# A row recurrence on five engines: the row loop written out

**Profile.** One profiled execution on the slowest core, in us unless ns is written; L12 is line 12 of the kernel. 1 busy time (PEld: TensorE's weight loads), 2 busy tenths in 40 slices (PEclk: granted clock), 3 DMA queues, 4 the chain that ended last, 5 costly groups with the idle time before them and its releaser, 6 DMA issues.

```text
span 1881.3 us, 41791 instructions
## 1 busy us (share of the span) xinstructions
PE 1657.9 (88%) x13820; PEld 1427.1 (76%) x13820; DVE 1234.6 (66%) x4010; ACT 1286.5 (68%) x2242; POOL 1302.5 (69%) x595
## 2 busy tenths in 40 slices
PE   0899999999999999999999999999999999297860
PEld 0788788887878787878787878788787888185650
DVE  5577667676767676767676767767676776396770
ACT  1777777676767676767676777767676777296760
POOL 3788878787878787878788887878787887300110
PEclk9999999999999999999999999999999999698985
DMA  3456656565656565646666565656566654559999
GB/s 120 169 197 214 217 192 215 172 215 197 211 191 218 176 213 183 231 162 216 206 211 212 184 216 184 211 188 216 174 211 211 211 189 144 202 198 250 219 208 198
DMA packets 318253, 374.11 MB, mean 199 GB/s; under 512 B 46480, under 2 KB 268048, under 8 KB 301072
## 3 DMA queue, kind: packets, MB, share of 16 engines
q1 hardware_dynamic: 300432, 336.69, 52.6%
q0 software_dynamic: 16512, 33.55, 9.8%
q10 hardware_dynamic: 1152, 1.45, 0.2%
HBM read 223.75 MB, written 135.32 MB: 191 GB/s over the span
## 4 chain that ended last, share of the span: by engine, by line
PE 83%; DMA 5%; issue 3%; DVE 3%; POOL 1%; ACT 1%; ACTq 0%; DVEq 0%; POOLq 0%; SPq 0%
PE gate_ps L391 54%; PE s_ps L369 18%; PE q_ps L416 4%; PE gate_ps L449 4%; PE p_ps L404 3%; DMA out<-slices 2%; DVE gate_ps L883 1%; DMA wx_scratch<-slices 1%; PE p_ps L449 1%; DMA slices<-wx_scratch 1%; DMA slices<-stats_scratch 0%; POOL slices L654 0%; ACT gate_ps L572 0%; ACT slices L627 0%; DMA slices<-w_ss 0%
## 5 line engine op out<-in xcount | busy, mean ns | idle before, releaser
L391 PE MATMUL gate_ps<-slices 128*128 128x256 f16 x9120 | 1133.5, 276 | 57.4 <-issue 52.0
L391 PEld LDWEIGHTS gate_ps<-slices 128*128 128x128 f16 x9120 | 902.3, 99 | 201.6 <-issue 55.8
L369 PE MATMUL s_ps<-slices 128*128 128x256 f16 x3048 | 425.6, 277 | 42.1 <-POOL slices L689 42.1
L659 POOL TENSOR_TENSOR slices<-slices 128x1024 f32<-128x1024 f32 x128 | 301.6, 2356 | 147.1 <-DMA slices<-stats_scratch 147.1
L583 ACT ACTIVATE gate_ps<-gate_ps,extra 128x512 f32<-128x512 f32 x384 | 286.8, 747 | 132.2 <-PE gate_ps L391 132.2
L369 PEld LDWEIGHTS s_ps<-slices 128*128 128x128 f16 x3048 | 302.9, 99 | 82.1 <-issue 43.0
L661 POOL TENSOR_TENSOR slices<-slices 128x1024 f32<-128x1024 f32 x128 | 301.7, 2357 | 10.0
L654 POOL TENSOR_TENSOR slices<-slices 128x16 f32<-128x16 f32 x67 | 194.3, 2901 | 164.0 <-DVE slices L793 157.0
L572 ACT COPY gate_ps<-s_ps 128x512 f32<-128x512 f32 x512 | 287.7, 562 | 9.1 <-PE s_ps L369 8.9
L809 DVE TENSOR_TENSOR gate_ps<-gate_ps,extra 128x512 f32<-128x512 f32 x128 | 89.5, 700 | 156.6 <-ACT gate_ps L583 156.6
L804 DVE TENSOR_TENSOR extra<-gate_ps,extra 128x512 f32<-128x512 f32 x128 | 88.5, 692 | 119.6 <-ACT gate_ps L583 119.4
(11 more groups left out here) (90 smaller groups left out, 1956.5 us busy)
## 6 DMA issues: line engine op xcount, KB each, us to landing
slices<-stats_scratch SPq DMA_DIRECT2D x128, 1024.0 KB, 4.9
slices<-xt SPq DMA_DIRECT2D x64, 512.0 KB, 7.5
slices<-x SPq DMA_DIRECT2D x64, 512.0 KB, 3.7
out<-slices SPq DMA_DIRECT2D x64, 512.0 KB, 4.8
x_scratch<-slices SPq DMA_DIRECT2D x64, 512.0 KB, 5.7
wx_scratch<-slices SPq DMA_DIRECT2D x128, 256.0 KB, 4.8
out<-slices POOLq DMA_DIRECT2D x8, 4096.0 KB, 45.6
slices<-wx_scratch SPq DMA_DIRECT2D x4, 4096.0 KB, 12.1
```

The source lines that it names most:

```text
L369: last = nc.tensor.matmul(s_ps[k % 2][:, 0:HALF].rearrange("c (j b) -> c j b", b=GB), w, v, start=(n == 0), stop=(n == len(parts) - 1))
L391: last = nc.tensor.matmul(pairs(gate_ps[k][:, :], q), w, v, start=False, stop=(n == len(steps) - 1), skip_group_check=True)
L659: nc.gpsimd.tensor_tensor(normed[ln], shape(src), shape(bc[ln][:, 1, :]), ALU.subtract).then_inc(centred[ln], 1)
```

**Timings so far.**

| what | before |
|---|---|
| median of 3 runs | 1888.55 us (1887.13 to 1888.72) |
| the profiled execution's own time | 1883.04 us |
| its span | 1881.3 us |
| instructions in the span | 41791 |
| PE busy | 1657.9 us (88%) |
| PEld busy | 1427.1 us (76%) |
| DVE busy | 1234.6 us (66%) |
| ACT busy | 1286.5 us (68%) |
| POOL busy | 1302.5 us (69%) |
| instruction queue | 138 packets, 2.26 MB |

**Task.**

```python
def step(carry, z_row):                # one image row, 64 of them in sequence
    h, c = carry
    z_ss = conv_1x3(h, W_ss)           # 4*128 outputs from 128 channels
    z = z_row + z_ss + b_ss            # z_row: masked 1x3 convolution of the layer-normed x
    i_g, f_g, o_g = (sigmoid(z[k]) for k in range(3))
    g = tanh(z[3])
    c = f_g * c + i_g * g
    h = o_g * tanh(c)
    return ((h, c), h)
...
x = x + conv_lstm(_ln_c(x))            # the rows
t = _to_tokens(x)
t = t + ffn(_ln_t(t))                  # Wx, batch norm, then a scan over the tokens
```

**Modification.** The three parts of the loop become one loop of the program that builds the kernel, so that all 67 steps are written out in the streams of all five engines, and every row index is a constant.

```diff
--- before.py
+++ after.py
@@ -202,12 +202,7 @@
             def one(t):
                 row(Row(t // PERIOD, t % PERIOD), stats1=0 <= t + 3 < H, spread1=0 <= t + 2 < H, ln1=0 <= t + 1 < H,
                     gates=0 <= t < H, tokens=0 <= t - 1 < H, ln2=0 <= t - 2 < H, late=0 <= t - 3 < H, t=t)
-            for t in range(-LEAD, PERIOD):
-                one(t)
-            with engine.Fori(1, H // PERIOD - 1) as i:
-                for p in range(PERIOD):
-                    row(Row(i, p), stats1=True, spread1=True, ln1=True, gates=True, tokens=True, ln2=True, late=True, t=None)
-            for t in range(H - PERIOD, H + 3):
+            for t in range(-LEAD, H + 3):
                 one(t)
```

**Effect.** New time over old: 0.9547, so faster.

| what | before | after |
|---|---|---|
| median | 1887.84 us (4 runs, 1885.8 to 1888.72) | 1801.95 us (4 runs, 1801.52 to 1803.12) |
| the profiled execution's own time | 1883.04 us | 1801.56 us |
| its span | 1881.3 us | 1799.7 us |
| instructions in the span | 41791 | 38244 |
| PE busy | 1657.9 us | 1628.5 us |

The ratio is 0.9547 (95% interval 0.9531 to 0.9564): the kernel became 85.9 us faster by the medians.

A forecast was written before the change was run, and what follows sets the result against it. TensorE was taken to bound the row loop; removing thirteen jumps of 6.4 us (83.7 us) from 1888.55 us gave 1804.9 us, and with one microsecond or so given back the forecast was 1806 us, range 1799 to 1820 us.

The forecast's parts named there:

- TensorE bounds the row loop: Row loop: TensorE works without a break inside a turn, 23.14 us a row, 92.6 us for four; GpSimd next fullest.
- written-out rows 60 and 61: Rows taken as straight code before the change, their transposes 23.14 us apart (1473.15 to 1496.29), showing TensorE unbroken.
- The missing time of a turn is the jump and the slow matmuls behind it: Turn of 99.0 us against 92.6: 6.4 us from the jump back (3.73 us) and 18 matmuls taking 4.02 us.
- Thirteen times 6.4 us, 83.7 us in all: Fourteen turns have thirteen jumps; removing them takes 83.7 us off the path that sets the end, 1888.55 to 1804.9 us.
- The forecast of 1806 us: Whole kernel: 1806 us, range 1799 to 1820 us; chance of being faster by over 0.2% put at 0.95.
- One microsecond given back by late transfers: Row work: about one microsecond of the saving lost, as the pauses also let late transfers catch up.
- The other engines' slack in a row: Each row: GpSimd keeps about 3 us of slack, so little of the saving should be given back.
- The rival: TensorE's clock falls when it works for longer without a break: Row work: lower clock for a tenth of 1481 us returns 148 us, about 1953 us; chance of slower 0.03.

**Why the prediction was right, and where its sum was off.**

The main cause: in the kernel before, TensorE stood still for 4.0 us at each of the 13 jumps that closed a turn of its own row loop, because the code at the target of the jump had to be fetched, and after twelve of these pauses the granted clock fell for a time, so that the next matmuls ran slower. The branch instructions that made these jumps lasted 5.8 to 6.5 us each. With the loop kept and a prefetch hint added they lasted 0.22 to 0.26 us, and the kernel took 1805.12 us. Written out, its stream has no such jump. With TensorE alone written out the kernel took 1802.0 us, with the other four engines alone written out 1885.44 us, against 1886.15 us before and 1801.95 us for the whole change.

**TensorE bounds the row loop.** Right. Written out, it was busy for 1,440 of the 1,440 us from 70 to 1510 us, at a granted clock of 1.00. One reading on the way was wrong. The two rows that were taken for written-out rows 60 and 61, at 1473.15 and 1496.29 us of the kernel before, still lie in the last turn of the loop: its last pause ends at 1420.56 us, and four rows of 23.14 us reach from there to 1513.1 us. They show that TensorE works without a break inside a turn, so the price of a jump stands, but they say nothing of straight code. The written-out rows behind the loop do, and they show the same full rate (busy us of PE, PEld, DVE, ACT and POOL, granted clock, DMA share, GB/s):

```profile
1514.00:1600.00 86.00, 86.00 (x772) 75.75 (x771) 57.72 (x165) 65.93 (x109) 68.08 (x31) 1.00 0.50 159
```

**The missing time of a turn is the jump and the slow matmuls behind it.** Right, and narrower than it was put: it is TensorE's own jump, with a far target. With the loop and its register waits kept, and a prefetch hint for the closing jump added, the pauses were gone. Thirteen short jumps put into the straight code left it at 1802.69 us. The Trainium skill, "Runtime: NRT & Kernel Launch", section "Instruction fetch mechanics", states that a taken branch whose target is not in the instruction memory's present window must wait for a DMA fetch of the target, and that the cost of fetching on in straight code is mostly hidden. By that rule, the trace agrees: 52.0 us of pauses in the loop, and none in the written-out rows. The Trainium skill, "Advanced Engine Details and Errata", section "Control Flow Timing", gives about 108 ns for a compare-and-branch. The traces here differ, and they decide: on TensorE such an instruction lasted about 210 ns where it jumped to a near target and about 80 ns where it didn't jump, and 5.8 to 6.5 us where it jumped back over a whole turn.

**Thirteen times 6.4 us, 83.7 us in all.** Here a term was mis-sized. The prediction took the price of a jump from the first twelve turns (99.00 us a turn less four rows of 23.14 us leaves 6.44 us) and used it for the thirteenth jump as well. The price of a jump can be read from these lines of the chain of waits of the kernel before (start us, us, what): the last matmuls ahead of a jump, and those that follow the first transposes behind it.

```profile
228.16 0.67 PE s_ps L369 x6
...
241.25 1.31 PE gate_ps L391 x12
...
1416.18 0.67 PE s_ps L369 x6
...
1426.85 1.31 PE gate_ps L391 x12
```

The same stretch of work takes 5.69 us in the kernel after (230.02 to 235.71 us). At the first jump it took 241.25 - 228.83 = 12.42 us, 6.73 us more. At the last it took 1426.85 - 1416.85 = 10.00 us, 4.31 us more. About 0.7 us of the difference is the pause itself (4.46 us ahead of the matmuls at the first jump, 3.72 us at the last). Most of the rest is the clock, as the busy times of the kernel before show around the two jumps (the granted clock is the third number from the right):

```profile
229.00:236.00 7.00, 2.73 (x13) 1.94 (x14) 2.65 (x4) 1.75 (x4) 6.84 (x4) 0.63 0.53 177
1417.00:1424.00 7.00, 3.17 (x28) 2.70 (x29) 2.65 (x4) 3.04 (x7) 6.84 (x4) 1.00 0.52 188
```

Behind the first pause the clock fell from its upper level of 2.4 GHz to the lower one of 1.2 GHz for a time (mean 0.63 of the upper), and 18 matmuls took 4.02 us in place of 1.97 us. Behind the last it stayed at 1.00. Twelve jumps at 6.44 us and one at 4.31 us make 81.6 us, which is the difference between the two spans. About two thirds of a jump's price was the pause, and a third the slow matmuls behind it.

**The forecast of 1806 us.** The measured 1801.95 us lies inside the range of 1799 to 1820 us. The forecast is 4 us too high. The prediction took a saving of 83.7 us from the median of before and then allowed one microsecond to be given back. The medians of before and after are 85.9 us apart, more than the 81.6 us of the two profiled executions, as the profiled execution of before (1883.04 us) was shorter than its median (1887.84 us).

**One microsecond given back by late transfers.** This did not happen. Written out, TensorE waited for no transfer and for no other engine between 70 us and the last row. The other engines' slack in a row was enough without the pauses.

**The rival: TensorE's clock falls when it works for longer without a break.** It did not. No pause broke the row work from 70 us to the last row, and the clock was 1.00 over the 1,440 us from 70 to 1510 us.

**What to carry to other kernels.**

Where the bounding engine shows a regular idle time called issue once in a turn of a hardware loop, price it as the period of the turn less the time of the same work where nothing interrupts it, because here the slow matmuls behind TensorE's pause made up a third of the price. Try the loop of the bounding engine first: here writing out TensorE's alone gave the whole gain, and a prefetch hint at the head of the turn gave nearly all of it with the loop kept. When a price is multiplied by a count, look at the first and the last case too, as the clock need not fall every time.

**What the runs showed of the hardware.**

- With the hint, the queue that brings TensorE's instructions listed 21 packets (0.34 MB) in place of 138 (2.26 MB). That count leaves no second fetch of the loop's code, neither at the jump nor earlier.
- The other four engines ran the same 14 turns with 19 packets in all on their instruction queue, and 69 when they were written out; their branches back lasted under 0.08 us. TensorE's loop was the only one whose code the queues show fetched anew in each turn, 9 packets each time.
- A pause of 3.7 to 4.5 us mostly let TensorE's clock fall, but not always (mean 0.63 in 7 us around the first jump, 1.00 around the last). It isn't always the last jump that is spared: with the other four engines alone written out, it was the fifth of the 13, at about 630 us (mean 1.00), and around the last the mean was 0.66. The kernel with the pauses also varied more from run to run: 1880.23 to 1890.14 us in 13 runs, against 1801.52 to 1803.12 us in four runs of the written-out kernel. The fastest of the 13 had the highest mean clock, 0.949 against 0.943 to 0.947 in the others, but that the clock is the reason for this spread was not tested.
